# Where POOL issues the embedding gathers within its iteration of a language-model tower

### What does this kernel compute?

```
h = base_weight[x] + (lora_A[x] @ lora_B) * 2.0
n = layernorm(h)
q, k, v = n @ Wq.T, n @ Wk.T, n @ Wv.T           # 8 heads of 32
for each chunk of tokens:
    o     = q @ state + tril(q @ k.T) @ v
    state = state + k.T @ v
o = rmsnorm(o / max(|sum(q * cumsum(k))|, 1)) * norm_w
h = h + o @ Wo.T
h = h + ffn(layernorm(h))                        # act_qdq, 4-bit weights, silu
```

### What was edited?

POOL's call `gather(u)`, which issues the two indirect DMAs for tile u+4, stands behind the first norm's `rstd` and in front of the state's mask and addition, instead of at the end of the iteration. Nothing else differs.

```diff
                     pool.tensor_tensor(rstd[:, c % 2, 0:1], vareps[:, c % 2, 0:1], minus_half[:, 0:1],
                                        ALU.pow).then_inc(rstd_ready, 1)
+                if fetch:
+                    gather(u)
                 c = u - 2
                 if due(g, c):
...
                     tile_wait(pool, vareps2_ready, g, c)
                     pool.tensor_tensor(rstd[:, c % 2, 1:2], vareps[:, c % 2, 1:2], minus_half[:, 0:1],
                                        ALU.pow).then_inc(rstd2_ready, 1)
-                if fetch:
-                    gather(u)
```

### What did one profiled run look like?

The page is one execution under the profiler, slowest core; times in us unless marked ns, Lnnn a source line. Parts: engine busy times, 40 slices in busy tenths (PEclk is TensorE's granted clock), DMA queues, the critical chain, the costliest instruction groups (busy, mean ns, idle before and its releaser), DMA issues.

```text
span 608.5 us, 11655 instructions
## 1 busy us (share of the span) xinstructions
PE 556.5 (91%) x3992; PEld 367.4 (60%) x3992; DVE 446.3 (73%) x850; ACT 330.9 (54%) x487; POOL 251.0 (41%) x315
## 2 busy tenths in 40 slices
PE   2578999999999999999778999998988999989997
PEld 2246877777777777787563444443333444458886
DVE  3678888888787888888873455579999898945542
ACT  0323444444444444444234665599997677769870
POOL 7145887777787777765430000035554000000000
PEclk9579999999999999999978999999999999989999
DMA  7000111110111010100000000000000000022543
GB/s 248 13 19 11 37 37 37 32 30 26 35 35 35 27 34 26 35 27 19 19 18 1 0 0 0 2 1 0 1 0 1 0 1 0 0 70 76 161 131 117
DMA packets 18956, 20.71 MB, mean 34 GB/s; under 512 B 2760, under 2 KB 17648, under 8 KB 18928
## 3 DMA queue, kind: packets, MB, share of 16 engines
q1 hardware_dynamic: 16368, 16.02, 8.2%
q0 software_dynamic: 2560, 4.33, 2.8%
HBM read 11.95 MB, written 8.39 MB: 33 GB/s over the span
## 4 chain that ended last, share of the span: by engine, by line
PE 65%; issue 11%; DVE 11%; POOL 8%; ACT 4%; DVEq 1%; POOLq 0%; ACTq 0%
PE side_ps L1439 9%; PE scores_ps L1504 4%; PE side_ps L1424 3%; PE scores_ps L1509 3%; PE scores_ps L1505 3%; PE side_ps L1504 3%; PE side_ps L1509 3%; PE side_ps L1505 3%; PE side_ps L1481 3%; POOL big L596 3%; PE scores_ps L1347 3%; PE side_ps L1366 2%; PE side_ps L1432 2%; PE side_ps L1592 2%; PE side_ps L1593 2%
## 5 line engine op out<-in xcount | busy, mean ns | idle before, releaser
L602 ACT ACTIVATE big<-side_ps 128x256 f16<-128x256 f32 (+5 forms) x169 | 66.4, 410 | 88.9 <-PE side_ps L1432 29.3
L602 ACT ACTIVATE quant<-big,scales 128x1536 int16<-128x1536 f32 (+3 forms) x50 | 75.4, 1511 | 13.3 <-DVE scales L858 13.3
L602 ACT ACTIVATE big<-side_ps,scales 128x256 f32<-128x256 f32 x96 | 38.8, 472 | 46.5 <-PE side_ps L1313 45.6
L567 POOL TENSOR_TENSOR onorm<-meansq,minus_half 128x8 f32<-128x8 f32 x32 | 53.0, 1658 | 24.5 <-DVE meansq L1074 24.5
L1439 PEld LDWEIGHTS side_ps<-big 128*128 128x128 f32 x512 | 61.4, 196 | 0.0
L1439 PE MATMUL side_ps<-big 128*128 128x33 f32 x512 | 61.4, 275 | 0.0
L1148 DVE TENSOR_REDUCE absmax<-big 128x1 f32<-128x1536 f32 (+1 forms) x32 | 55.7, 1745 | 0.1
L982 DVE TENSOR_SCALAR big<-big,meanvar,rstd 128x256 f32 (+1 forms) x64 | 39.6, 619 | 14.2 <-POOL rstd L573 8.0
L1347 PE MATMUL scores_ps<-big 32*128 32x128 f32 x512 | 43.9, 317 | 0.0
L1045 DVE TENSOR_TENSOR big<-scores_ps,xregion 128x512 f32<-128x512 f32 x64 | 43.3, 679 | 0.0
L589 POOL TENSOR_SCALAR gate_hi<-quant 128x512 f32<-128x512 int16 x15 | 9.3, 620 | 79.7 <-ACT quant L602 77.4
(11 more groups left out here) (181 smaller groups left out, 1462.5 us busy)
## 6 DMA issues: line engine op xcount, KB each, us to landing
h_kept<-big SPq DMA_DIRECT2D x32, 128.0 KB
xregion<-h_kept SPq DMA_DIRECT2D x8, 512.0 KB, 3.9
out_h<-xregion SPq DMA_DIRECT2D x16, 256.0 KB, 2.4
xregion<-in_L_ffn_w_up SPq DMA_DIRECT2D x1, 768.0 KB
xregion<-in_L_ffn_w_gate SPq DMA_DIRECT2D x1, 768.0 KB
xregion<-in_L_ffn_w_down SPq DMA_DIRECT2D x1, 768.0 KB
big<-in_L_tok_base_weight,idx_slot POOLq DMA_INDIRECT x32, 2.9
big<-in_L_tok_lora_A,idx_slot POOLq DMA_INDIRECT x32, 2.4
```

Of the source, the lines that this page charges most:

```text
L567: pool.tensor_tensor(onorm[:, c % 2], meansq[:, c % 2], minus_half[:], ALU.pow).then_inc(onorm_ready, 1)
L602: return act.activation(dst, src, ACT.Copy, scale=scale)
```

### How long did it take before?

| | |
|---|---|
| Time, median of 3 (lowest, highest) | 610.84 us (609.76, 615.15) |
| Profiled execution, its time / its span | 610.35 us / 608.5 us |
| Busy over the span: PE, DVE, ACT, POOL | 556.5 (91%), 446.3 (73%), 330.9 (54%), 251.0 (41%) us |
| Busy from 100 to 150 us: PE, DVE, ACT, POOL | 48.65, 40.55, 21.66, 38.62 us of 50 |
| Granted TensorE clock from 50 to 300 us | 1.00 |
| Chain that ended last: PE, issue, DVE, POOL, ACT | 65%, 11%, 11%, 8%, 4% |

### What was predicted before the run?

TensorE bounds the kernel before at 8.19 us a tile; with the gathers, POOL's 10.08 us loop sets the pace, about 1.85 us more per tile. Over 26 iterations that is 48 us, taken as 46, giving 656 us, range 640 to 668.

### What happened to the run time?

Slower: a run takes 10.6% more time than it did.

| | before | after |
|---|---|---|
| Time, median (lowest, highest) | 612.93 us of 4 (609.76, 615.15) | 677.72 us of 4 (676.42, 678.98) |
| Ratio, 95% interval | | 1.1058 [1.1012, 1.1105] |
| Profiled execution, its time / its span | 610.35 / 608.5 us | 677.32 / 675.5 us |
| Busy: PE, DVE, ACT, POOL | 556.5, 446.3, 330.9, 251.0 us | 602.6, 445.8, 331.3, 250.3 us |
| Mean granted TensorE clock | 0.969 | 0.907 |

The change costs 65 us, 10.6%; the forecast was 656 us. POOL, DVE and ACT do the same work in the same time. TensorE runs the same 3992 matmuls and is busy 46 us longer. Two things are to be explained: the longer time of a tile, and the fall of TensorE's granted clock.

What follows compares the result with a forecast made beforehand.

Steps and rivals of the forecast that it cites:

- TensorE sets the pace before: Between about 52 and 280 us TensorE bounds the kernel, busy 48.65 of 50 us, at 8.19 us a tile.
- a second loop just beside it: POOL's onorm, DVE, TensorE's LoRA product, h, variance, rstd, mask, addition, next onorm just fits; onorm waits 0.68 us for meansq.
- The gathers cost nothing at the end of the iteration: There POOL's 2.49 us of gathers ran while TensorE and DVE worked towards the next rstd.
- The new loop takes 10.08 us: Onorm's end to rstd 3.73, rstd 0.57, gathers 2.49, mask 0.73, addition 0.74, onorm 1.66, two gaps of 0.08 us.
- 26 x 1.85 = 48, taken as 46 us: Loss over 26 iterations with both a gather and an onorm, lowered because TensorE's waits may shorten a few links.
- A fall of TensorE's clock: In TensorE's new gaps, a lower clock would push towards slower, beyond the range; no size given.
- rstd may not hang on the onorm before it: Gathers only shift POOL's phase; onorm comes 1.8 us later once, about 613 us; chance of within 1%: 0.05.

### Why was the prediction right in its direction and too small in its size?

The forecast was 656 us in a range of 640 to 668, and 677.7 were measured, against 612.9 before. The main cause of the loss: the two gathers, 2.50 us of POOL's time with their gaps, now stand in a closed loop. They come between two results of POOL, the first norm's factor (rstd) and the output norm's factor (onorm); onorm is waited for by VectorE, and VectorE's product by TensorE, whose LoRA product for a later tile leads through VectorE (h and its variance) to the next rstd. From onorm to onorm a tile took 8.24 us on average before and takes 9.91 us at the full clock after. With the state's mask and addition (1.57 us) moved out of the same loop, and the gathers left at the new place, a tile took 8.37 us and the kernel 612.1 us, as before the change. The loop accounts for about 42 us of the loss. Some 20 us more came with TensorE's clock, which fell to half, again and again, behind the waits that the loop opened.

- *TensorE sets the pace before, at 8.19 us a tile, with a second loop just beside it.* Right. Before, VectorE took up onorm 0.10 us after its end, and POOL's loop still had 0.68 us to spare, its wait for the mean square (meansq); after, VectorE waits 1.37 us for onorm. The mean of the periods before was 8.24 us, since some take 8.6.
- *The gathers cost nothing at the end of the iteration.* Right. With the gathers at the end and 2.43 us of plain POOL work at the new place, the kernel took 672.6 us, and POOL still waited 0.43 us for the variance behind the gathers.
- *The new loop takes 10.08 us, 1.85 more than before.* Nearly right: 9.91 us, 1.67 more than the mean of 8.24. The difference was also taken wrongly: 10.08 - 8.19 is 1.89, not 1.85. The loop was 0.17 us shorter than forecast, of which 0.11 lie between onorm's end and rstd (3.73 forecast, 3.62 found), and the tiles before were 0.05 us longer on average than the 8.19.
- *26 x 1.85 = 48, taken as 46 us.* With 1.89 it would have been 49. The loop's part came out at about 42 us over 25 periods. A kernel that had the clock at 1.00 from 100 to 300 us took about 660 us, 47 more than the 613.2 of before, close to the 656 forecast.
- *A fall of TensorE's clock would push the time beyond the range.* This is the step that failed: it was named and then priced at nothing, outside range and sum. The clock fell from 1.00 to a mean of 0.79 to 0.93 in the stretches of 50 us, and this cost about 20 us by the periods (10.71 us on average against 9.91 at the full clock). With ten matmuls that nobody reads put into each wait the clock was 1.00 from 100 to 300 us and the time 18 us lower, at 659.95 us. That 20 us term takes the forecast of 656 to 676; measured were 677.7.
- *Against it: rstd may not hang on the onorm before it, then the delay comes once and the time is about 613 us.* It does hang on it: the chain of waits runs from onorm through o_n, its transposes, the LoRA product, h and the variance to rstd. With one gather of the two in the loop the kernel took 628.6 us, at 8.90 us a tile against 8.24: a loss for every tile, not one at the start.

What the profile before said of the clock: from 300 to 320 us TensorE was busy 14.62 us of 20 and the granted clock was 0.74; from 30 to 40 us it was busy 5.91 of 10 and had 0.83. The forecast's own loop leaves TensorE at most 8.19 us of work in 10.08, about 81%, with a wait in every tile. That is busier than in those two stretches, but idler than the 97% of 100 to 150 us, where the clock was 1.00, so there was a reason not to price a fall at nothing. What it would cost the profile before didn't show; that it was some 20 us is known from the runs alone. The kernel with one gather in the loop, with TensorE busy 46.6 to 47.3 us of every 50 from 50 to 250 us, kept its clock at 1.00. That the clock follows how busy TensorE has been of late is what the Trainium skill states in "TensorE: Matmul & The Clock Gate", section "What's actually happening"; the changed kernel's rows agree, with 1.61 and 1.10 us busy of 2 in the stretches ahead of a fall.

### What carries over to other kernels?

When work is moved within an engine's order, look for the loop that runs through that engine and back to it by way of the others, and add up its links; an engine that is busy only 60% of the time (POOL, 28 to 32 us of 50 in the changed kernel) can set the pace through the order in which it does things. Work for a later tile belongs where the engine waits for its own result to come back, here behind onorm; and what is short and waited for goes ahead of what is not. If the sum says that TensorE will get a wait in every tile, give the fall of its clock a price of its own, from stretches of the same trace in which it was about as idle, or, where there are none, widen the range towards the slower side.

### What did the hardware show that was not expected?

- The clock of the changed kernel fell though TensorE was never idle for more than 1.3 us at a time in the stretch looked at (busy 1.61, then 1.10 us of 2, then 1.2 GHz for about 10 us), and it came back after a stretch in which TensorE, now slower, was busy all the time (2.00 of 2 us from 168 to 178). The kernel thus went between tiles of 9.9 us and pairs such as 10.60 and 12.47 us (162.69 to 173.29 to 185.76 us).
- Ten more matmuls in each iteration made the changed kernel 18 us faster: 1.25 us of work each time, put where TensorE would have waited for VectorE.
- With one gather fewer in the loop the sum gave 8.66 us a tile, and 8.90 were measured: other waits had begun to bind. VectorE's two short operations denom and meansq, 0.17 us each before, took 0.71 and 0.44 us in the tile looked at, while POOL executed the state's mask and addition, and ended 0.04 and 0.02 us behind them. So when an operation moves in time on POOL, look also at what it comes to overlap on VectorE.
